# Three indirect stores of routed rows under way in place of two, in a decoder layer with a mixture of experts

## The diff under test

The number of stores that may be under way becomes three in place of two. `SENT_AHEAD` is used in the wait before each store, and in `batch_sent`, which waits for the last `SENT_AHEAD` stores of a batch. The gathers' number stays at three. Four semaphores, taken in turn by the stores, stay as they are.

```diff
-SENT_AHEAD, GOT_AHEAD = 2, 3
+SENT_AHEAD, GOT_AHEAD = 3, 3
```

## The program it belongs to

```python
x = x + attn(_layernorm(x))                      # 32 query heads, 8 key heads, top-k blocks
x = x + xattn(_layernorm(x), ctx_2048, ctx_2048) # 8 heads
x = x + moe(_layernorm(x))

def moe(x):                                      # x: 2048 tokens x 256
    shared_out = silu(x @ shared_gate_w) * (x @ shared_up_w) @ shared_down_w
    probs = softmax(x @ gate_w)                  # 64 experts
    topk_w, topk_idx = top_k(probs, 8)
    topk_w = topk_w / sum(topk_w)
    combine = zeros((T, E)).at[arange(T)[:, None], topk_idx].add(topk_w)
    for e in experts:
        acc += combine[:, e] * ((silu(x @ gw[e]) * (x @ uw[e])) @ dw[e])
    return acc + sigmoid(x @ shared_expert_gate_w) * shared_out
```

## The kernel as it stood

| what | before |
|---|---|
| median of 3 runs | 999.36 us (995.24 to 1002.95) |
| span of the profiled execution | 1000.0 us |
| TensorE busy | 810.3 us (81%) |
| VectorE busy | 654.2 us (65%) |
| GpSimd busy | 581.4 us (58%) |
| ScalarE busy | 533.3 us (53%) |
| 128 indirect stores (L1824), busy | 123.5 us |
| idle time of GpSimd just before them | 111.9 us |
| share of the stores' transfers in the chain that ended last | 19% |
| mean granted clock of TensorE | 0.895 |

### One profiled run, no edit

The page is one execution under the profiler, slowest core; times in us unless marked ns, Lnnn a source line. Parts: engine busy times, 40 slices in busy tenths (PEclk is TensorE's granted clock), DMA queues, the critical chain, the costliest instruction groups (busy, mean ns, idle before and its releaser), DMA issues.

```text
span 1000.0 us, 21154 instructions
## 1 busy us (share of the span) xinstructions
PE 810.3 (81%) x6280; PEld 640.0 (64%) x6311; DVE 654.2 (65%) x1963; ACT 533.3 (53%) x1373; POOL 581.4 (58%) x768
## 2 busy tenths in 40 slices
PE   5988999999999999877787865224899999989702
PEld 3766777777777777655555533113789988888601
DVE  6747778787887786987777743241456567666545
ACT  2424677667766776655554443112567777666400
POOL 3685657666767862005653445465699355555665
PEclk9987999999999999989888887555999999999955
DMA  6200212222222113645547654524767799989635
GB/s 153 61 21 17 70 49 83 66 69 83 71 66 71 45 43 78 144 102 159 165 151 229 212 169 148 192 85 155 236 207 217 220 295 297 280 273 283 200 99 158
DMA packets 128908, 143.03 MB, mean 143 GB/s; under 512 B 25619, under 2 KB 114262, under 8 KB 128798
## 3 DMA queue, kind: packets, MB, share of 16 engines
q1 hardware_dynamic: 116510, 108.11, 36.6%
q0 software_dynamic: 12288, 33.57, 10.7%
HBM read 78.54 MB, written 62.93 MB: 141 GB/s over the span
## 4 chain that ended last, share of the span: by engine, by line
DMA 26%; PE 19%; POOL 7%; issue 7%; DVE 4%; ACT 1%; SPq 0%; POOLq 0%; another core or an unknown queue 0%; DVEq 0%; ACTq 0%
DMA xs<-xrow,slot_idx 19%; PE bank L2247 6%; PE bank L2264 5%; DMA got_rows<-ys,slot_idx 5%; POOL got_rows L2403 4%; PE bank L2237 3%; DVE xmax L1514 2%; POOL xs L1824 1%; PE bank L2256 1%; PE bank L1504 1%; PE bank L1581 1%; DMA ctx_in<-xs 1%; PE bank L1606 1%; DMA got_rows<-row_tables 0%; DVE X L2459 0%
## 5 line engine op out<-in xcount | busy, mean ns | idle before, releaser
L1824 POOL DMA_INDIRECT xs<-xrow,slot_idx x128 | 123.5, 965 | 111.9 <-DMA xs<-xrow,slot_idx 101.5
L2403 POOL DMA_INDIRECT got_rows<-ys,slot_idx x128 | 123.3, 963 | 92.0 <-DMA got_rows<-ys,slot_idx 45.3
L947 ACT ACTIVATE probs<-bank 128x512 f32<-128x512 f32 x192 | 113.9, 604 | 85.2 <-PE bank L759 48.1
L2247 PE MATMUL bank<-up_res,x_turned 128*128 (+1 forms) x768 | 121.0, 281 | 5.5 <-DVE hid_s L2325 5.0
L2325 DVE TENSOR_TENSOR hid_s<-gate_s,bank 128x128 f32<-128x128 f32 x192 | 54.8, 286 | 106.8 <-ACT gate_s L2299 105.5
L2264 PE MATMUL bank<-down_res,hid_t 128*128 (+1 forms) x384 | 114.8, 381 | 0.1
L1681 ACT ACTIVATE probs<-bank 128x512 f32<-128x512 f32 x128 | 75.6, 612 | 68.0 <-PE bank L1581 67.6
L2247 PEld LDWEIGHTS bank<-up_res,x_turned 128*128 128x128 f32 x768 | 103.1, 195 | 7.8 <-issue 5.9
L1514 DVE TENSOR_REDUCE xmax<-bank 128x2 f32<-128x512 f32 x128 | 85.2, 687 | 34.4 <-PE bank L1504 34.4
L2293 ACT COPY x_turned<-bank 128x256 f32<-128x256 f32 x192 | 72.5, 377 | 37.7 <-PE bank L2237 37.5
L2459 DVE SCALAR_TENSOR_TENSOR X<-got_rows,left,X 128x256 f32<-128x256 f32 x128 | 61.7, 482 | 40.9 <-DMA got_rows<-ys,slot_idx 38.2
(11 more groups left out here) (366 smaller groups left out, 2158.1 us busy)
## 6 DMA issues: line engine op xcount, KB each, us to landing
ys<-y_tile SPq DMA_DIRECT2D x64, 256.0 KB
xs<-zero_b SPq DMA_DIRECT2D x16, 512.0 KB, 3.2
ys<-xn SPq DMA_DIRECT2D x32, 256.0 KB
up_res<-in_w_up SPq DMA_DIRECT2D x6, 1280.0 KB, 7.4
keys_x<-key_rows_x SPq DMA_DIRECT2D x32, 192.0 KB
ctx_in<-in_ctx SPq DMA_DIRECT2D x32, 128.0 KB, 2.4
key_rows_x<-ctx_hi SPq DMA_DIRECT2D x256, 16.0 KB, 1.5
query_x<-xq_rows_hi SPq DMA_DIRECT2D x64, 64.0 KB
```

Of the source, the lines that this page charges most:

```text
L947: nc.scalar.activation(probs[:, u, :], SCORE[u % 2][:], ACT.Exp, scale=SCALE)\
L1824: nc.gpsimd.indirect_dma_start(out=xs, out_offset=bass.IndirectOffsetOnAxis(ap=slot_idx[:, r, k:k + 1], axis=0), in_=xrow[r % XROW_RING][: ...
L2247: last = nc.tensor.matmul(bank[2 + j % 2][:, 0:128], x_turned[j % 2][:, c * 128:c * 128 + 128], w[:, 256 * c:256 * c + 192].rearrange("p ( ...
L2403: nc.gpsimd.indirect_dma_start(out=got_rows[:, g % GOT_RING, :], out_offset=None, in_=ys[0:T * (E + 8 * r + 8), :], in_offset=bass.Indirec ...
```

## Timing with the edit

The kernel now needs 2.7% less time.

The changed kernel takes 974.21 us (median of 4 runs, 968.65 to 975.6) against 1000.7 us for the kernel before (4 runs, 995.24 to 1002.95; one run more than in the table of the time before). The ratio is 0.9733 with a 95% interval of 0.9691 to 0.9775: 2.7% faster, 26.5 us between the medians. The profiled execution has a span of 972.7 us, against 1000.0 us.

A forecast was written before the change was run, and what follows sets the result against it. The prediction took the kernel to be bound by its 128 indirect stores from 453 to 691 us. Some 30 landings at 1 us plus 5 us from quiet stores, less about 4 us contention, gave 31 us: 968 us, range 950 to 988 us.

The forecast's parts named there:

- The chain of indirect stores sets the end: From 453 to 691 us the 128 indirect stores bound the kernel; when the last one lands sets the end.
- Long landings bring most: Stores that land late, as behind the 6.15 us gap: a third store hides about 1 us of some 30 each.
- Quiet stores: Undisturbed stores on GpSimd go from 1.33 to 1.25 us each, about 0.07 us a store, adding 5 us.
- Minus about 4 us for more contention: Deduction of about 4 us from the gain of the stores, because a third one under way adds contention.
- Rows arrive only as cross attention makes them: Supply of rows to the stores, one reason why all 79 us can't come; no size of its own.
- The gain passes to the end in full: After the stores: all 31 us reach the end, since nothing else bounds the gap before the experts.
- The other side: Stores share a throughput limit, so a third only lands later and slows loads beside it: about 1003 us; no separate chance.

## Afterwards

### Why the prediction was right

The prediction was 968 us, 950 to 988 us, with 0.87 for faster; 974.21 us was measured, 26.5 us faster where 31 us were forecast (1000.7 us before). The main cause is that GpSimd, which writes the experts' rows to DRAM with 128 indirect stores and waited for the store two back, waits less for landings: 45.2 us in place of 101.5 us, so that the last store starts 30.7 us and the span ends 27.3 us earlier. By point:

- **The chain of indirect stores sets the end.** Right. With one, two, three, four and eight stores under way the last store starts at 856.8, 691.5, 660.8, 648.4 and 639.9 us, and the profiled spans are 1163.3, 1000.0, 972.7, 955.1 and 944.3 us: from the last store to the end it is always 304 to 312 us.
- **Long landings bring most, about 30 us: some 30 landings at 1 us each.** Right. GpSimd's gaps of over 0.6 us that ended on a store were 46 in the kernel before and 20 in the changed one; beyond the 0.30 us of every store they held 66.5 and 34.5 us, so 32.0 us went. With three stores in flight only in batches 5 to 11, where the long landings lie, the time was already 980.55 us and the last store 19.9 us earlier. With the large loads of expert weights moved behind the stores, a third store was worth 12.0 us at the last store in place of 30.7 us, in one profiled execution each.
- **Quiet stores bring at most 0.07 us each, about 5 us.** Right: the gaps of 0.44 us became 0.30 us, and beyond 0.30 us the gaps of up to 0.6 us held 4.9 us before and nothing after. With three in flight in batches 12 to 15 alone the last store came 6.8 us earlier, of which 1.1 us was there when batch 12 began. That is more than 32 times 0.07 us: six gaps of 0.74 to 1.87 us went too, in a stretch where no large load was under way.
- **Minus about 4 us for more contention.** No run shows this term by itself. The stores lost no throughput by being more: between 516 and 600 us their queue moved 4.59 MB with two in flight and 7.21 MB with eight, while the other queue moved 11.72 and 12.24 MB; the median landing grew from 2.4 to 3.0 us with three and 2.8 us with eight. What did take from the gain ahead of the last store was the supply by cross attention, of the next point. That the sum of 31 us met the 30.7 us measured at the last store is therefore partly luck: one deduction of a few us stood where another came.
- **Rows arrive only as cross attention makes them.** Right as a limit, but it got no price in the sum. With three in flight GpSimd waited 5.2 us for rows, and 3.4 us in 4 waits for cross attention's data of another instruction that it runs between stores; with two in flight it had neither wait. With four in flight the wait for rows was 23.3 us and with eight 23.9 us.
- **The gain passes to the end in full.** Nearly. The experts' first transpose on TensorE starts 29.3 us earlier, the end comes 27.3 us earlier. From the last store to the end the changed kernel's profile has 311.9 us in place of 308.5 us; the first of the experts' transposes to the start of the last one from the same buffer took 240.6 us in place of 238.3 us, with a granted clock of TensorE of 0.97 in their last 60 us where it was 1.00. The profiles with four and eight in flight have 306.7 and 304.4 us from the last store to the end, so this is within what profiled executions vary by and is not shown to be an effect of the change.
- **The other side: the stores share a limit of throughput, so that a third only lands later, about 1003 us.** It did not come. Four in flight took 958.18 us and eight 951.42 us, so the engines had room, and three was still too few.
- **A rival not in the prediction: that row buffers which come free sooner were the way.** A fifth row buffer with two stores in flight made the rows ready 12.8 us sooner and left the last store at 690.3 us and the ratio at 0.9979 (0.9955 to 1.0004).

What stays open is how the long landings divide in the stretch 516 to 600 us between the large weight loads and cross attention's own loads. With the weights loaded seven batches of cross attention earlier and two stores in flight the time fell only to 991.07 us, 12.4 us at the last store, since the stores fell behind in the early batches instead and did not catch up.

### What to carry to other kernels

Where an engine issues transfers in a chain and waits for the one n back, compare its own step (here 0.96 + 0.30 us) with the landing and the 0.27 us behind it, divided by n. With the shortest landing of 2.4 us that hides the problem, since two in flight give 1.33 us a store; the long landings beside large loads decide it. Go on adding transfers in flight until the waits for them are gone from the profile and another wait has taken their place: here that was at eight (1.2 us left), worth 4.4% against 2.7% for three. The kernel with eight in flight also had eight semaphores in place of four. A wait elsewhere for the same transfers (ScalarE's 34.3 us) may be only their echo: a fifth buffer took 14.4 us of it away and gained nothing that could be measured.

### What the runs showed of the hardware

- The step from one indirect store of 128 rows of 1 KB to the next is never under 1.25 us on GpSimd, mostly 1.26 us, of which 0.96 us is work and 0.30 us gap, even with eight in flight and nothing to wait for. Whether fewer, larger stores would help from there on was not tried.
- The shortest landing is 2.4 us with one, two, three and eight in flight. The longest was 8.7 us in the kernel before and 9.2 us with three in flight and the up weights loaded earlier, both beside a load of 1280 KB on another queue, which itself takes 7.4 us (median in the kernel before).
- Between 516 and 600 us all queues together moved 195 GB/s with two stores in flight and 233 GB/s with eight: a stretch whose DMA share looks busy (0.75 between 530 and 560 us in the kernel before) still had room for a queue that offered more work.
